# Edge network of a graph network: source sums with 128-lane one-hots, reflections in pairs on one ring of slots

## The edit

The 256-lane one-hots for the source sums become 128-lane ones, in four buffers. Which half of the window a source belongs to is kept as a mark ("src_upper"); VectorE multiplies the messages with it into a third part of "msg_out" ("mask_msgs"), and one matmul per tile sums the message and its masked copy side by side. The final addition of the two halves goes. The first reflection of a turn and the second of the turn before are done by the same VectorE instructions, over two slots of "xs_ring", "refl" and "prods"; the square is a third slot of "prods", so that one reduction makes three sums. ScalarE makes an additional copy of the reflection with its two vectors swapped ("swapped"). The order on ScalarE, on TensorE and on VectorE is changed, and one memset before the edge network moves.

```diff
-        xs_buf = [sb(f"xs_buf{k}", [P, 2, CH, XW], of=pe_) for k in range(4)]
+        xs_ring = sb("xs_ring", [P, 7, 2, CH, XW], of=pe_)
...
-        lane_hot = [sb(f"lane_hot{k}", [P, 2 * CH, 2 * P], BF16, of=pe_) for k in range(2)]
+        lane_hot = [sb(f"lane_hot{k}", [P, 2 * CH, P], BF16, of=pe_) for k in range(4)]
...
-        refl = [sb(f"refl{k}", [P, 2 * CH, 2, D], of=pe_) for k in range(4)]
-        sqr = [sb(f"sqr{k}", [P, 2 * CH, 2, D], of=pe_) for k in range(2)]
-        prod = [sb(f"prod{k}", [P, 2 * CH, 2, D], of=pe_) for k in range(2)]
-        mirr = [sb(f"mirr{k}", [P, 2 * CH, 2, D], of=pe_) for k in range(2)]
-        whole = [sb(f"whole{k}", [P, 2 * CH, 2, D], of=pe_) for k in range(2)]
-        low = [sb(f"low{k}", [P, 2 * CH, 2, D], of=pe_) for k in range(2)]
-        dots = [sb(f"dots{k}", [P, 2 * CH, 2], of=pe_) for k in range(2)]
-        scale2 = [sb(f"scale2{k}", [P, 2 * CH, 2], of=pe_) for k in range(2)]
+        refl = sb("refl", [P, 4, 2 * CH, 2, D], of=pe_)
+        prods = sb("prods", [P, 3, 2 * CH, 2, D], of=pe_)
+        low = sb("low", [P, 2 * CH, 2, D], of=pe_)
+        dots = sb("dots", [P, 3, 2 * CH, 2], of=pe_)
+        scale2 = sb("scale2", [P, 2, 2 * CH, 2], of=pe_)
         rel_neg = sb("rel_neg", [P, FAR_TILES], of=pe_)
-        apart = sb("apart", [P, FAR_TILES, 2 * P], BF16, of=pe_)
-        msg_out = [sb(f"msg_out{k}", [P, 2, 2 * CH, RW], BF16, of=pe_) for k in range(2)]
-        rel_st = [sb(f"rel_st{k}", [P, 2 * CH, 2], BF16, of=pe_) for k in range(2)]
+        apart = sb("apart", [P, FAR_TILES, P], BF16, of=pe_)
+        msg_out = [sb(f"msg_out{k}", [P, 3, 2 * CH, RW], BF16, of=pe_) for k in range(2)]
+        rel_st = [sb(f"rel_st{k}", [P, 2, 2 * CH, 2], BF16, of=pe_) for k in range(4)]
...
+        XW_AT, MIRR_AT, WHOLE_AT = 0, 4, 6
+
         def top_half(of):
 
             return of[:, :, :, :].bitcast(BF16).rearrange("p t s (c k) -> p t s c k", k=2)[:, :, :, :, 1]
+
+        def ring_pair(at):
+
+            return xs_ring[:, at, :, :, D:3 * D].rearrange("p h t (s c) -> p (h t) s c", s=2)
+
+        def ring_top(at):
+
+            of = xs_ring[:, at, :, :, :].bitcast(BF16)[:, :, :, 2 * D:6 * D]
+            return of.rearrange("p h t (s c k) -> p (h t) s c k", s=2, k=2)[:, :, :, :, 1]
...
             def copy_rel(i, q):
-                if later(i, q, 2):
-                    act.wait_ge(lhot_ready, i * 4 + (q - 1))
-                rel = src_rel[:, bass.ds(i * (8 * CH) + 2 * CH * q, 2 * CH)]
-                act.activation(rel_st[q % 2][:, :, :], rel.unsqueeze(2).to_broadcast([P, 2 * CH, 2]), ACT.Copy).then_inc(rel_copied, 1)
+                if later(i, q, 4):
+                    act.wait_ge(masked, i * 4 + (q - 3))
+                for k, of in enumerate((src_rel, src_upper)):
+                    at = of[:, bass.ds(i * (8 * CH) + 2 * CH * q, 2 * CH)]
+                    last = act.activation(rel_st[q % 4][:, k, :, :], at.unsqueeze(2).to_broadcast([P, 2 * CH, 2]), ACT.Copy)
+                last.then_inc(rel_copied, 1)
...
-                    last = act.activation(apart[:, t, :], iota_b[:, :], ACT.Abs, bias=rel_neg[:, t:t + 1])
+                    last = act.activation(apart[:, t, :], iota_b[:, 0:P], ACT.Abs, bias=rel_neg[:, t:t + 1])
                 last.then_inc(apart_ready, 1)
                 act.wait_ge(apart_ready, i * 4 + (q + 1))
-                if later(i, q, 2):
-                    act.wait_ge(pacc_ready, i * 4 + (q - 1))
-                act.activation(lane_hot[q % 2][:, NEAR:, :], apart[:, :, :], ACT.Relu, scale=-1.0,
+                if later(i, q, 4):
+                    act.wait_ge(pacc_ready, i * 4 + (q - 3))
+                act.activation(lane_hot[q % 4][:, NEAR:, :], apart[:, :, :], ACT.Relu, scale=-1.0,
...
-                for c, of in enumerate((whole[s], low[s])):
-                    last = act.activation(msg_out[s][:, :, :, c * D:(c + 1) * D].rearrange("p s t c -> p t s c"), top_half(of), ACT.Copy)
+                act.activation(msg_out[s][:, 1, :, 3 * D:RW], dst_part[:, bass.ds(i * (8 * CH) + 2 * CH * q, 2 * CH), :], ACT.Copy)
+                for c, of in enumerate((ring_top(WHOLE_AT), top_half(low))):
+                    last = act.activation(msg_out[s][:, 0:2, :, c * D:(c + 1) * D].rearrange("p s t c -> p t s c"), of, ACT.Copy)
...
             def reflected(i, q):
                 act.wait_ge(pv_ready, i * 4 + (q + 1))
-                if later(i, q, 2):
-                    act.wait_ge(xs_used, i * 4 + (q - 1))
-                if later(i, q, 4):
-                    act.wait_ge(group_done, i * 4 + (q - 3))
+                if later(i, q, 1):
+                    act.wait_ge(xs_used, i * 4 + q)
                 of = ps_v.rearrange("p t (s c) -> p t s c", s=2)
-                act.activation(refl[q % 4][:, :, :, :], of, ACT.Copy)
-                act.activation(sqr[q % 2][:, :, :, :], of, ACT.Square).then_inc(refl_ready, 1)
+                act.activation(refl[:, q % 2, :, :, :], of, ACT.Copy)
+                act.activation(prods[:, 2, :, :, :], of, ACT.Square).then_inc(refl_ready, 1)
+
+            def swapped(i, q):
+                of = ps_v.rearrange("p t (s c) -> p t s c", s=2)
+                act.activation(refl[:, 2 + q % 2, :, ::-1, :], of, ACT.Copy).then_inc(rev_ready, 1)
 
             def turn(i, q, ahead=2):
-                if later(i, q, 1):
-                    reflected(i, q - 1)
-                if later(i, q, 3):
-                    copy_pieces(i, q - 3)
                 act.wait_ge(ph_ready, i * 4 + (q + 1))
                 for h in range(2):
                     at = slice(h * 2 * P, (h + 1) * 2 * P)
@@ -894,10 +903,13 @@
                 if later(i, q, 1):
                     copy_rel(i, q - 1)
                     lane_ends(i, q - 1)
+                    far_hots(i, q - 1)
+                reflected(i, q)
                 if ahead > 0:
                     turned_pairs(i, q + 1)
-                if later(i, q, 1):
-                    far_hots(i, q - 1)
+                swapped(i, q)
+                if later(i, q, 2):
+                    copy_pieces(i, q - 2)
...
             def collect(i, q):
                 s = q % 2
-                pe.wait_ge(msgs_ready, i * 4 + (q + 1))
-                pe.wait_ge(pieces_copied, i * 4 + (q + 1))
+                pe.wait_ge(masked, i * 4 + (q + 1))
                 pe.wait_ge(lhot_ready, i * 4 + (q + 1))
                 pe.wait_ge(far_ready, i * 4 + (q + 1))
                 if later(i, q, 1):
                     pe.wait_ge(acc_added, i * 8 + 2 * q)
                 for h in range(2):
                     for t in range(CH):
-                        for half in range(2):
-                            last = mm(ps_acc[h][:, half * 3 * D:(half + 1) * 3 * D],
-                                      lane_hot[s][:, h * CH + t, half * P:(half + 1) * P], msg_out[s][:, 1, h * CH + t, 0:3 * D],
-                                      start=t == half == 0, stop=t == CH - 1 and half == 1)
+                        last = mm(ps_acc[h].rearrange("p (k c) -> p k c", k=2), lane_hot[q % 4][:, h * CH + t, :],
+                                  msg_out[s][:, 0::2, h * CH + t, 0:3 * D], start=t == 0, stop=t == CH - 1)
                 last.then_inc(pacc_ready, 1)
...
             def turn(i, q, ahead=True):
@@ -1148,12 +1155,8 @@
                 last.then_inc(ph_ready, 1)
                 if ahead:
                     expand(i, q + 1)
-                if later(i, q, 3):
-                    collect(i, q - 3)
-                if ahead:
-                    pairs_turned(i, q + 1)
                 if later(i, q, 1):
-                    pe.wait_ge(refl_ready, i * 4 + q)
+                    pe.wait_ge(rev_ready, i * 4 + q)
                 mm(ps_v, top3[:, :], b2p[:, :, :], start=True, stop=False)
                 for h in range(2):
                     pe.wait_ge(hid_ready, i * 8 + (2 * q + h + 1))
@@ -1161,6 +1164,10 @@
                         at = (2 * h + t // 4) * P
                         last = mm(ps_v[:, h * CH + t, :], hid[:, t % 4, at:at + P], w2c[:, :], start=False, stop=h == 1 and t == CH - 1)
                 last.then_inc(pv_ready, 1)
+                if ahead:
+                    pairs_turned(i, q + 1)
+                if later(i, q, 3):
+                    collect(i, q - 3)
...
+            dve.wait_ge(rel_turned, 1)
+            step(v.tensor_scalar(src_upper[:, 0:n], src_rel[:, 0:n], float(P), None, ALU.is_ge))
+            v.scalar_tensor_tensor(src_rel[:, 0:n], src_upper[:, 0:n], -float(P), src_rel[:, 0:n], ALU.mult, ALU.add).then_inc(rel_ready, 1)
...
             def lane_hots(i, q, piece):
-                s, at = q % 2, slice(piece * 4, min(piece * 4 + 4, NEAR))
+                s, at = q % 4, slice(piece * 4, min(piece * 4 + 4, NEAR))
                 if piece == 0:
                     dve.wait_ge(rel_copied, i * 4 + (q + 1))
-                    if later(i, q, 2):
-                        dve.wait_ge(pacc_ready, i * 4 + (q - 1))
```

(184 more changed lines are left out.)

12 lines of the change are left out of this document (4 added, 8 removed).

## The computation

```python
    def _L0_gnn_ref(x, edge_index, W1, b1, W2, b2):
        import jax, jax.numpy as jnp
        import numpy as np
        STALK_DIM = 16
        N_NODES = 6250
        N_EDGES = 50000
        HIDDEN = 64
        d = x.shape[1]
        n = x.shape[0]
        src, dst = (edge_index[0], edge_index[1])
        xs, xd = (x[src], x[dst])

        def reflection(a, b):
            h = jax.nn.relu(jnp.concatenate([a, b], axis=1) @ W1.T + b1)
            return h @ W2.T + b2

        def householder(v):
            vn = v / jnp.maximum(jnp.linalg.norm(v, axis=1, keepdims=True), 1e-12)
            return jnp.eye(d, dtype=v.dtype)[None] - 2.0 * vn[:, :, None] * vn[:, None, :]
        F_s = householder(reflection(xs, xd))
        F_d = householder(reflection(xd, xs))
        L_sd = -jnp.einsum('eki,ekj->eij', F_s, F_d)
        ones_e = jnp.ones(src.shape[0], dtype=x.dtype)
        deg = jnp.zeros(n, dtype=x.dtype).at[src].add(ones_e).at[dst].add(ones_e)
        deg_inv_sqrt = 1.0 / jnp.sqrt(jnp.maximum(deg, 1e-05))
        coef = deg_inv_sqrt[src] * deg_inv_sqrt[dst]
        msg_s = coef[:, None] * jnp.einsum('eij,ej->ei', L_sd, xd)
        msg_d = coef[:, None] * jnp.einsum('eji,ej->ei', L_sd, xs)
        out = x - jnp.zeros_like(x).at[src].add(msg_s) - jnp.zeros_like(x).at[dst].add(msg_d)
        return jax.nn.relu(out)
...
        def gcn_conv(h, W, b):
            hw = h @ W
            msg = hw[row] * norm[:, None]
            agg = jax.ops.segment_sum(msg, col, num_segments=N)
            return agg + b
        h = jnp.tanh(gcn_conv(x, W1, b1))
        h = jnp.tanh(gcn_conv(h, W2, b2))
        return h
    x = _layernorm(x + _L0_gnn_ref(x, edge_index, ...), axis=-1)
    x = _layernorm(x + _L1_gnn_ref(x, edge_index, ...), axis=-1)
```

## Baseline

| | before |
|---|---|
| time, median of 3 | 7535.2 us |
| profiled execution, its own time | 7544.6 us |
| its span | 7542.9 us |
| VectorE busy | 6630.6 us (88%) |
| TensorE busy | 4906.7 us (65%) |
| ScalarE busy | 4952.1 us (66%) |
| GpSimd busy | 3117.7 us (41%) |
| mean granted TensorE clock | 0.714 of full |

### Its profile

How to read it: one execution, slowest core, us unless ns; L and a number is a source line. 1 busy time by engine, 2 the same in 40 slices (tenths; PEclk the granted TensorE clock), 3 DMA queues, 4 the chain that set the end, 5 groups by cost and what they waited for, 6 DMA issues and landing times.

```text
span 7542.9 us, 258653 instructions
## 1 busy us (share of the span) xinstructions
PE 4906.7 (65%) x90754; PEld 4320.6 (57%) x90998; DVE 6630.6 (88%) x10610; ACT 4952.1 (66%) x13066; POOL 3117.7 (41%) x2219
## 2 busy tenths in 40 slices
PE   4610005777299898888899998666566666566664
PEld 3510005666177777777777777555456555555553
DVE  9999945666299999999999999788899899999998
ACT  6931222333188888888888888788566677566775
POOL 6441066777533333333333332455200587100885
PEclk8755557999577778887777777555566677666777
DMA  4100007999233333333333332333499534698334
GB/s 62 14 11 2 14 11 278 404 390 389 72 96 106 102 106 101 107 101 104 104 102 106 101 107 80 105 96 96 114 296 292 171 107 110 196 294 278 110 109 91
DMA packets 510711, 1043.85 MB, mean 138 GB/s; under 512 B 125668, under 2 KB 316484, under 8 KB 497572
## 3 DMA queue, kind: packets, MB, share of 16 engines
q1 hardware_dynamic: 376804, 761.05, 28.7%
q0 software_dynamic: 113920, 281.72, 15.3%
q10 hardware_dynamic: 19904, 0.13, 0.2%
HBM read 756.46 MB, written 286.18 MB: 138 GB/s over the span
## 4 chain that ended last, share of the span: by engine, by line
DVE 34%; issue 25%; DMA 10%; ACT 9%; DVEq 7%; POOL 7%; PE 6%; ACTq 2%; SPq 0%; POOLq 0%
DMA xd_rows<-xd_out 7%; DVE wide_hotb L1942 4%; POOL got L623 4%; PE ps L1221 3%; DVE keys L1437 3%; DVEq L1729 3%; DVE whole L1818 2%; DVEq L1867 2%; DVE mirr L1822 2%; DVE acc L1734 2%; DVE low L1825 2%; DVE prod L1786 2%; DVE keys L1436 2%; DVE wide_hotb L1725 2%; DMA got<-msg_rows,dst_idx 2%
## 5 line engine op out<-in xcount | busy, mean ns | idle before, releaser
L623 POOL DMA_INDIRECT xs_buf<-xd_rows,src_idx x488 | 878.2, 1800 | 1786.3 <-DVE mirr L1822 1669.6
L1187 PE MATMUL ps<-got,wide_hotb 128*128 128x96 bf16 x14064 | 1091.3, 253 | 632.9 <-DVE got L1884 380.9
L1187 PEld LDWEIGHTS ps<-got,wide_hotb 128*128 128x128 bf16 x14064 | 931.8, 125 | 792.2 <-issue 344.2
L623 POOL DMA_INDIRECT got<-val_rows,dst_idx x586 | 829.1, 1415 | 1306.5 <-DMA val_rows<-val_out 1079.0
L1942 DVE TENSOR_SCALAR wide_hotb<-sw_inb,slot_id 128x2048 bf16<-128x2048 bf16 x976 | 922.6, 1015 | 55.1 <-PE ps L1221 55.0
L1725 DVE TENSOR_TENSOR wide_hotb<-dst_key,iota_b 128x1792 bf16<-128x1792 bf16 x879 | 953.5, 1085 | 13.2 <-ACT dst_key L944 9.2
L1162 PEld LDWEIGHTS ps<-w2c,hid 128*128 128x128 f32 x7808 | 952.8, 199 | 13.6
L1162 PE MATMUL ps<-w2c,hid 128*128 128x32 f32 x7808 | 929.4, 279 | 19.5 <-issue 8.9
L1113 PEld LDWEIGHTS ps<-wide_tab,wide_hot 128*128 128x128 bf16 x23424 | 633.5, 102 | 517.6 <-DVE wide_hot L1719 492.4
L1221 PE MATMUL ps<-wide_tabb,wide_hotb 128*128 128x48 bf16 x15616 | 635.4, 206 | 362.2 <-DVE wide_hotb L1942 259.6
L1221 PEld LDWEIGHTS ps<-wide_tabb,wide_hotb 128*128 128x128 bf16 x15616 | 589.4, 112 | 408.4 <-ACT val_out L983 333.8
(11 more groups left out here) (413 smaller groups left out, 10406.5 us busy)
## 6 DMA issues: line engine op xcount, KB each, us to landing
dw_in<-dst_wide SPq DMA_DIRECT2D x96, 1312.0 KB
xd_rows<-xd_out SPq DMA_DIRECT2D x128, 984.0 KB
sw_in<-src_wide SPq DMA_DIRECT2D x244, 512.0 KB, 4.7
sw_inb<-src_wide SPq DMA_DIRECT2D x244, 512.0 KB, 5.2
val_rows<-val_out SPq DMA_DIRECT2D x488, 192.0 KB, 4.2
sw_inb<-src_byte SPq DMA_DIRECT2D x244, 256.0 KB, 4.5
msg_rows<-msg_out SPq DMA_DIRECT2D x244, 200.0 KB, 2.5
dw_in<-dst_byte SPq DMA_DIRECT2D x32, 656.0 KB
```

The lines of the kernel that those rows point to most:

```text
L623: return pool.indirect_dma_start(out=into, out_offset=None, in_=table, in_offset=bass.IndirectOffsetOnAxis(index, 0))
L1187: last = mm(ps_sum[q].rearrange("p (k c) -> p k c", k=2), lane_hot2[q][:, t, :], got[q][:, :, at:at + 3 * D], start=t == 0, stop=t == 2 * ...
```

## Timing with the edit

Faster: a run takes 2.7% less time than it did.

The changed kernel takes 7322.58 us (median of 8 runs, 7308.57 to 7345.11) beside 7530.77 us for the kernel before (8 runs, 7482.16 to 7553.13): ratio 0.9734, interval 0.9709 to 0.9759, 208 us by the medians. The profiled executions span 7336.0 and 7542.9 us.

A forecast was written before the change was run, and what follows sets the result against it. VectorE was taken to set the edge network's pace: net 0.67 us saved makes 10.8 us a turn 10.1, at most 163 us; allowing for the other engines, 10.25, so 0.55 times 244, 135 us less: 7400 us, range 7320 to 7490.

The forecast's parts named there:

- a loop of TensorE and ScalarE: Edge network, new order: reflected values, transposed copy, hidden product, expansion and second product in one loop, estimated at 9.8 to 10.2 us.
- three lane one-hots: VectorE, edge network turn: half the lanes makes each of three one-hots 0.27 us less, 0.80 us saved.
- three pairs of operations: VectorE, edge network turn: three pairs of operations become one operation each, 0.20 us saved.
- three reductions in one: VectorE, edge network turn: three reductions become one of 1536 elements, 0.14 us saved.
- masked copy: VectorE, edge network turn: the added masked copy of 768 elements costs about 0.47 us.
- The cap: Edge network: with three engines within half a microsecond of each other, a turn was taken as 10.25 us, not 10.1.
- the wait for the wide one-hots: TensorE, edge network: this loss should go, as the one-hots come half a turn earlier; no separate size given.
- The way to a slower kernel: Edge network: paired operation, reflection and falling TensorE clock make engines wait in a ring; turn 11.0 us, kernel 7585; slower 0.11.
- Outside the edge network: Outside the loop: one sum over the halves goes, two small operations for the upper mark come; counted as even.

## Afterwards

### Why the prediction was right, and where its sum was off

The measured time was 7322.58 us, 208 us less than the kernel before (7530.77 us), and the forecast was 7400 us, 135 us less, range 7320 to 7490. Direction and cause were right, the size too small.

**Main cause.** The edge network runs 244 turns, and VectorE's own stream of work sets their length before and after. The turn fell from 10.79 to 10.05 us, 0.737 us, which is 179 us over the network. VectorE was busy 98.2% of the stretch from 2500 to 4100 us before and 98.9% after: its busy time fell from 10.60 to 9.94 us a turn, 0.66 us, and its idle time from 28.9 to 18.3 us in the stretch, 0.08 us a turn. With the changed kernel, splitting the paired operations again cost 0.284 us a turn (7414.23 us), and putting the 256-lane one-hots back cost 0.66 (7480.77 us, of which 0.13 are slower wide one-hots). Taking a third of the expansion's matmuls from TensorE changed nothing (turn 10.08 us, 7329.05 us).

**The sum, term by term.** The forecast added up what VectorE saves, 0.67 us, and took 0.12 off for a loop of TensorE and ScalarE. The measured column is the mean time from one start to the next, over the turns between 2500 and 4100 us, changed kernel less kernel before:

| us a turn | forecast | measured |
|---|---|---|
| three lane one-hots, 0.60 to 0.34 each | -0.80 | -0.79 |
| three pairs of operations, 1.20 to 1.14 each | -0.20 | -0.20 |
| three reductions in one, 1.79 to 1.66 | -0.14 | -0.13 |
| masked copy | +0.47 | +0.41 |
| short products, reciprocal and sums | 0 | +0.08 |
| first wide one-hot and the wait behind it, 0.92 to 0.66 | 0 | -0.26 |
| other wide one-hot and the wait behind it, 0.66 to 0.81 | +0.12 | +0.15 |
| turn | -0.55 | -0.74 |

The priced terms are good to a few hundredths. An operation costs about 0.07 us fixed beside 0.53 us for 512 fp32 elements, and this held at the new sizes: 1.14 us for 1024 and 1.66 us for 1536. The Trainium skill, "Vector Engine (DVE) Microarchitecture Reference", section 5.2, gives 1.0417 ns a column and about 75 ns an instruction; the trace agrees (0.53 and 0.07 us for 512). The masked copy has two prices: it holds VectorE for 0.41 us, but with 15 of its 16 tiles left out the turn fell only by 0.18 (10.05 to 9.88 us, 7291.0 us), since part of what it saves comes back as a wait behind it (0.77 us from the reciprocal to the second sum with the whole copy, 0.59 with the short one).

**The term left out.** The forecast's sum held only lengths of operations. The kernel before also had a wait in front of its first sum, where VectorE goes through two register loads of its own; in the changed order these stand further ahead of the sum, and the wait is gone: 0.26 us a turn from start to start, of which the profile shows 0.20 as idle time. The forecast put it at nothing, and it is what 10.25 us a turn lacked.

**The cap.** The 0.12 us was set because the loop of TensorE and ScalarE was estimated at 9.8 to 10.2 us a turn and three engines within half a microsecond were held to slow each other to 10.25. What came is of that size: VectorE now idles 0.11 us a turn before the paired product, 9.8 of 18.3 us in the stretch waiting for ScalarE, 8.0 for nothing that the profile names. But the size is in part luck, since nothing was added up to get it, and the loop doesn't hold a turn at 10.25 us: with the short masked copy it kept up with a turn of 9.88 us, at the same 0.11 us idle. With TensorE's work cut the idle time was 0.13, so less work on TensorE doesn't remove it; since the granted clock fell from 0.85 to 0.78 in that run, what part of it is TensorE's stays open.

Of the 73 us between the 135 forecast and the 208 measured, 45 lie in the network's turns and 28 outside it or in the scatter of the runs. Busy shares mislead here. TensorE is busy 96.3% of the stretch, yet with 64 matmuls for 96 in the expansion it was busy 94.1%.

**The new order of TensorE.** The forecast said it put the work in one loop with ScalarE and that the wait for the wide one-hots would go. The first came, the second for the most part: weight loads waited 313.1 us for them in 1600 us before and 86.5 after, with another 92.2 us that the profile puts to nothing. But the order is a condition of the gain, not an extra. With source sums and transposes put back ahead of the second product the turn was 11.89 us and the kernel 7798.56 us (one run), slower than the kernel before, and VectorE waited 1.9 us a turn for the reflection. And in the kernel before, with its orders, the one-hots alone changed left the turn at 10.78 us (7506.66 us, ratio 0.9983, interval 0.9960 to 1.0007): VectorE's work fell by 0.26 us a turn, and its idle time before the sums rose by 0.25, from 0.20 to 0.44. In both kernels 1.92 us run there from the end of the last subtraction but one ("low") over two register loads to the sum, and the 256-lane one-hot had filled more of it. That kernel computes wrong results and is read for its times alone.

**The way to a slower kernel.** A ring of waits with a falling clock was to give 11.0 us a turn. The ring is there (ScalarE waits 43.8 us in 1600 for VectorE's paired subtraction) but VectorE has 2.8 us of other work between that subtraction and the next paired product (3210.54 to 3213.32 us), and ScalarE's four copies need 2.1 (3211.16 to 3213.23). And the clock did the opposite: as TensorE's waits went, the granted clock in the stretch rose from 0.80 to 0.85.

**Outside the edge network.** Counted as even, and it is: the first wide one-hot starts 3.3 us later than before (2052.6 to 2055.9), and from the last third piece to the first matmul of the next stage it is 2.7 us less (17.9 to 15.2). Behind the last third piece the profiled span gains 24 us in all, in stages that the change hardly touches. The expansion of the two graph convolutions took 1553.6 us from its first to its last one-hot before and 1519.8 after, and 1514.1 to 1540.3 in six other kernels that leave it alone, each from one execution: I read this as scatter between executions, of which the kernel before had the longest; no run shows it apart from the kernels. The runs of the kernel before differ as much: of 13 the fastest took 7471.65 us at a mean granted clock of 0.740 and the slowest 7557.00 us at 0.708.

### What to carry to other kernels

When one engine is busy 98% of a stretch and its operations are short, sum its own start-to-start times, add the engine's own waits (register loads in its queue) as terms, and take that sum in full until a run shows that another loop binds; another engine at 96% may only be working at a lower clock. Price an operation by what stands behind it: an operation between a result and its user costs less than its length, and a shorter filler in front of register loads can save nothing until the order is changed too. Pair operations to save their fixed 0.07 us each only with an order that brings both halves' inputs in time.
